# GpSimd's order in a routed expert stage: the gather for four tiles on ahead of the scatter-add of its round

### What does this kernel compute?

```python
# x (4, 512, 512), ctx_1024 (4, 512, 256)
x = x + tanh(g_xattn) * xattn(layernorm(x), ctx_1024)    # softmax(q k^T) of ctx, applied to layernorm(x)
x = x + tanh(g_ffn) * ffn(layernorm(x))

def ffn(X):                      # E = 8 experts, K = 2, DIM = 512, INTER = 352
    scores = sigmoid(X @ gate_w.T)
    _, idx = top_k(scores + router_bias, 2)
    w = take(scores, idx); w = w / sum(w)                # weights of the two chosen experts
    y[e] = (silu(X @ W1[e]) * (X @ W3[e])) @ W2[e]
    return sum over the chosen e of w * y[e] + shared(X) # shared: the same form, INTER = 704
```

### Which lines change?

GpSimd's loop over the first 32 rounds issues the gather for tile t+4 ahead of the add of tile t, where it stood behind it. The rounds after the 32nd, which have this order already, stay as they are, and so do all waits.

```diff
             for t in range(LT):
-                add_tile(t)
                 if t < LT - 1:
                     gather(t + 4)
+                add_tile(t)
             with ExitStack() as tail:
                 for t in range(LT, RT):
                     tail.enter_context(pool.If(n_used > t))
                     if t + 3 < RC:
                         gather(t + 3)
                     add_tile(t)
```

### What did one profiled run look like?

How to read it: one execution, slowest core, us unless ns; L and a number is a source line. 1 busy time by engine, 2 the same in 40 slices (tenths; PEclk the granted TensorE clock), 3 DMA queues, 4 the chain that set the end, 5 groups by cost and what they waited for, 6 DMA issues and landing times.

```text
span 616.6 us, 10967 instructions
## 1 busy us (share of the span) xinstructions
PE 575.5 (93%) x3250; PEld 521.2 (85%) x3251; DVE 308.9 (50%) x673; ACT 233.3 (38%) x471; POOL 177.2 (29%) x170
## 2 busy tenths in 40 slices
PE   6888999999999999998979799999999999999993
PEld 5677898889889899987868699988999898999992
DVE  2877754665443415579573244444444444444442
ACT  3776443536211311111101245444454444544542
POOL 2696400010030060000003034343434443344332
PEclk8799999999999969999989899999999999999997
DMA  8981200002031150002332445747444665434443
GB/s 308 408 295 68 90 15 1 1 35 92 12 137 44 54 195 2 1 0 88 129 146 67 144 110 95 204 84 214 77 92 87 196 159 137 88 68 72 93 76 52
DMA packets 21520, 65.31 MB, mean 106 GB/s; under 512 B 2672, under 2 KB 2928, under 8 KB 20592
## 3 DMA queue, kind: packets, MB, share of 16 engines
q0 software_dynamic: 10432, 27.46, 20.9%
q1 hardware_dynamic: 11056, 37.44, 16.5%
HBM read 46.28 MB, written 18.61 MB: 105 GB/s over the span
## 4 chain that ended last, share of the span: by engine, by line
PE 70%; DMA 10%; DVE 6%; POOL 5%; issue 4%; ACT 2%; SPq 0%; ACTq 0%; POOLq 0%; DVEq 0%
PE bank L1104 44%; PE bank L1136 19%; DMA out<-ysb,row_idx 5%; DMA xs<-xn_dram,row_idx 4%; PE bank L1126 3%; PE bank L1276 2%; PE bank L1111 2%; POOL ring_l L501 2%; POOL out L554 2%; DMA gate_in<-gates 1%; DVE acc L790 1%; DVE st L810 1%; PE bank L1258 1%; ACT ysb L732 1%; DVE tile_hot L996 0%
## 5 line engine op out<-in xcount | busy, mean ns | idle before, releaser
L554 POOL DMA_INDIRECT out<-ysb,row_idx x37 | 70.9, 1917 | 153.6 <-ACT ysb L732 131.3
L1104 PE MATMUL bank<-ring_h,xT_h 128*128 x304 | 102.8, 338 | 5.0 <-issue 3.5
L1104 PE MATMUL bank<-ring_l,xT_h 128*128 x304 | 99.0, 326 | 0.0
L1104 PE MATMUL bank<-ring_h,xT_l 128*128 x304 | 98.7, 325 | 0.0
L1136 PE MATMUL bank<-ring_h,gT_h 128*128 (+3 forms) x207 | 83.2, 402 | 9.2 <-DVE gT_l L783 9.2
L1104 PE MATMUL bank<-ring_h,xTs_h 128*128 128x352 f32 (+2 forms) x272 | 91.7, 337 | 0.0
L1104 PE MATMUL bank<-ring_h,xTs_l 128*128 128x352 f32 (+2 forms) x272 | 88.7, 326 | 0.0
L1104 PE MATMUL bank<-ring_l,xTs_h 128*128 128x352 f32 (+2 forms) x272 | 88.6, 326 | 0.0
L1136 PE MATMUL bank<-ring_l,gT_h 128*128 (+3 forms) x207 | 82.2, 397 | 0.0
L1136 PE MATMUL bank<-ring_h,gT_l 128*128 (+3 forms) x207 | 82.1, 397 | 0.0
L536 POOL DMA_INDIRECT xs<-xn_dram,row_idx x40 | 39.6, 991 | 112.1 <-DVEq L1054 100.2
(11 more groups left out here) (187 smaller groups left out, 965.1 us busy)
## 6 DMA issues: line engine op xcount, KB each, us to landing
raw_l<-wall SPq DMA_DIRECT2D x7, 2196.0 KB, 8.3
raw_l<-wall SPq DMA_DIRECT2D x12, 549.0 KB, 9.6
ring_h<-wall POOLq DMA_DIRECT2D x12, 549.0 KB, 6.8
acc<-x SPq DMA_DIRECT2D x4, 1024.0 KB, 11.9
xn_dram<-rows SPq DMA_DIRECT2D x16, 256.0 KB, 2.0
out<-acc SPq DMA_DIRECT2D x4, 1024.0 KB, 5.3
ctx_f<-ctxT SPq DMA_DIRECT2D x4, 512.0 KB, 7.1
xs<-xn_dram,row_idx POOLq DMA_INDIRECT x40, 4.2
```

The costliest lines, as they stand in the source:

```text
L554: pool.indirect_dma_start(out, bass.IndirectOffsetOnAxis(row_idx[:, t:t + 1], 0), ysb[:, t % 2, :], None, compute_op=ALU.add).then_inc(s_a ...
L1104: o = t_.matmul(out, s, m, start=(n == 0), stop=(n == 3 * len(pairs) - 1))
```

### How long did it take before?

| | before |
|---|---|
| time, median of 3 | 621.5 us (618.29 to 621.91) |
| profiled execution: time | 618.4 us |
| profiled execution: span | 616.6 us |
| granted TensorE clock, mean | 0.972 |
| TensorE matmuls busy | 575.5 us (93%) |
| VectorE busy | 308.9 us (50%) |
| ScalarE busy | 233.3 us (38%) |
| GpSimd busy | 177.2 us (29%) |
| gathers `xs<-xn_dram,row_idx`, x40 | 991 ns each on GpSimd, 4.2 us from issue to landing (median) |
| adds `out<-ysb,row_idx`, x37 | 1917 ns each on GpSimd |

### What happened to the run time?

The kernel now needs 0.85% less time.

| | before | after |
|---|---|---|
| time, median of 6 | 620.52 us (618.02 to 621.91) | 614.87 us (613.38 to 615.38) |
| profiled execution: time | 618.4 us | 613.38 us |
| profiled execution: span | 616.6 us | 611.6 us |
| transposes that waited for a gather | 4, 4.1 us | none |
| last add issued by GpSimd at | 607.52 us | 602.51 us |

The ratio is 0.9915, with a 95% interval of 0.9895 to 0.9934. The time fell by 5.65 us; 4.5 us were predicted, and the 614.87 us lie in the range. Between the two profiled executions the difference is 5.0 us. Of the four timed executions of the kernel that moves the gather in four single rounds, two took 634.7 us at a lower mean granted clock (0.958 and 0.961, where the other two had 0.972); these two are not used, why they were longer is not known, and no ratio is given.

The account below looks back on a forecast made before the run. The prediction took TensorE to set the pace where the change acts, held up by four late gathers. Removing four stalls of 1.13 us gave 621.5 - 4.5 = 617.0 us, with a range of 614.0 to 620.0.

Parts of the forecast that it names:

- That TensorE sets the pace and a late gather stops it: Routed stage: TensorE paces rounds of 6.72 us and is held up only four times by unlanded gathered tiles, 4.1 us.
- That a gather may stay slow and still be in time: GpSimd's queue: the gather starts about 6.7 us earlier, may still take 6 us or more, and all four stalls go.
- That nothing behind would take the gain back: Path behind the stalls: no slack absorbs them, as adds wait for copies and copies for TensorE; 4.5 us gained.
- slow adds, through the two copy buffers: Adds beside weight loads: a faster TensorE could wait for copies, at worst ending 4.5 us slower, at 626.0 us; held unlikely.
- The size of a stall, and the base: Routed stage: one stall costs 1.13 us, four cost 4.5 us, taken from a base of 621.5 us.

### Why was the prediction right, and where it fell short?

**The main cause.** Four gathered tiles reached SBUF too late for their transpose, each beside a weight load, and TensorE, which sets the pace, waited. Issued one round earlier, the gathers of these tiles start some 3 us ahead of the load and land after 4.1 to 4.4 us. The gathers that now stand beside the loads are as slow as the old ones (6.6 us at worst, both times), but they are for the next tile and have a round to spare. The trace before has four such waits, 4.1 us, and the trace after has none. The lead of the kernel after grows by 1.10, 1.56, 1.37 and 1.00 us at these four places and nowhere else, 5.03 us, and the profiled executions differ by 5.0 us. With the old order put back in just those four rounds of 31 the kernel took 620.44 us against 620.06 for the one before: the whole gain was gone and four waits of 4.2 us were back.

**That TensorE sets the pace and a late gather stops it: right.** With three extra pairs of loads at other rounds, the kernel before had seven waits in place of four and took 625.22 us; the changed kernel with the same loads had none and took 615.37 us, 9.85 us less. The Trainium skill, in "DMA: Bandwidth & Descriptors", section "Issuing engines are not separate DMA queues", says that DMAs started by SyncE and by GpSimd run on the same 16 engines and interleave. The trace agrees: before the change SyncE's load starts at 392.32 us, and GpSimd's gather from 395.91 lands after 6.20 us in place of the median 4.2.

```profile
392.32 0.33 SPq L414 DMA_DIRECT2D raw_l<-wall  x1
```

**That a gather may stay slow and still be in time: right, but at another tile.** It was argued that one round, 6.7 us, of lead covers some 2 us of lateness. The gather for the first stalled tile went from 395.91 us to 388.97 us, which put it ahead of the load: it landed after 4.3 us, and its transpose ran at 401.18 us without a wait. The slow landing passed to the next tile, whose gather from 395.85 us took 6.2 us and was needed only at 407.93 us. There the lead did what was argued.

**That nothing behind would take the gain back: right.** It was feared that slow adds, through the two copy buffers, would stop a faster TensorE. GpSimd did wait for an add more often, 8 times for 4, but at the first load the second add after the slow one waited for its copy again (413.70 us), and no wait of TensorE for a copy shows. The end of the program moved by as much as the lead that was left behind the last stall: the last add went from 607.52 to 602.51 us.

**The size of a stall, and the base: where the number was off.** The forecast of 617.0 us was 2.1 us above the 614.87 measured. Of this 1.0 us is the base: 621.5 was the median of three executions of the kernel before, and that of six is 620.52. The rest is the gain. Its sum was 4 x 1.13 = 4.5 us, with one stall, read from the chain, taken for all four. They measured 1.10, 1.56, 1.37 and 1.00, 5.03 us. The total of the waits could have told it: 4.1 us of idle time, and behind a wait the four matmuls of a transposed tile take 0.66 us in place of 0.44, so 4.1 + 4 x 0.22 = 5.0 us. The medians differ by 5.65 us; the interval of the ratio allows 4.1 to 6.5 us, and whether other executions of the kernel before stalled for longer than the profiled one stays open.

**What the prediction had not seen.** It treated the move as one round of lead for each gather by itself. It is also a matter of what stands in front of a gather in GpSimd's program. An add that waits for a slow add holds every gather behind it. With the order changed in only one round at each load, the stalled tile was in time and the next one late by up to 2.9 us, held behind an add that waited (8.52 us at the first load). The kernel took 622.54 and 624.67 us where the one before took 620.06, and 25 rounds of its trace took 177.45 us in place of 173.30. With two rounds changed, the second at the load, the next tile was late by at most 0.8 us and the time was 617.12 us against 619.36. The full change has neither trouble. A gather is still held behind the waiting add, until 404.12 us at the first load, but it is for a tile that is transposed only at 414.67 us; and as every round has the new order, two gathers in a row stand nowhere beside a load. The Trainium skill, same page, section "Anatomy of one DMA — SWDGE (gpsimd) path", states that DMA engines do not wait on semaphores and that any such wait happens on the issuing sequencer before dispatch. The traces agree: with one round changed at each load, GpSimd's next gather begins only after the waiting add has been issued (408.13 after 406.25 us).

### What carries over to other kernels?

Count a prefetch's slack against its landing in the worst place, beside the large loads, and not against its median; here, in the old order, 4.2 us would have fitted and 6.2 did not. On an engine that issues in order, put prefetches ahead of the transfers that wait, and do it in every round: where it was moved in part here, the lateness passed to the next tile, or two prefetches met the load. To price stalls, it was better here to take the total of their waits and add what each restart costs than to multiply the one that was looked at.

### What did the runs show that was not expected?

**With two gathers just ahead of a load, everything beside it was slower.** Where the order is changed in single rounds, two gathers follow each other directly. With the pair at 391.12 and 392.42 us and the load issued at 394.40, as with one changed round at each load, the two loads of that stretch landed after a median of 10.5 us and the slow add after up to 10.2 us; with the pair one round earlier, as with two changed rounds, they took 8.0 us and at most 8.1 us. The rows of the loads, with one changed round at each load and then with two (380 to 440 us; operation, engine, count, KB each, median us to landing):

```profile
raw_l<-wall SPq DMA_DIRECT2D x2, 2196.0 KB, 10.5
```
```profile
raw_l<-wall SPq DMA_DIRECT2D x2, 2196.0 KB, 8.0
```

Why the transfers of that pair should cost so much was not tried.

**A lower clock followed two of the longer stalls.** In the kernel before with the extra loads, one transpose waited 1.9 us, until 461.68 us. Then the granted clock fell. The stretches of its trace (us, busy time of each engine, then the clock, DMA share and GB/s):

```profile
454.00:462.00 8.00, 6.08 (x35) 5.33 (x34) 3.42 (x7) 3.20 (x6) 3.97 (x4) 0.99 0.80 205
462.00:466.00 4.00, 4.00 (x18) 3.96 (x17) 0.05 (x1) 0.00 (x0) 0.00 (x1) 0.59 0.52 119
466.00:470.20 4.20, 4.20 (x26) 3.74 (x25) 2.46 (x3) 2.59 (x4) 0.98 (x1) 1.00 0.00 0
```

At 0.59 most of that stretch ran at the lower of the two levels, 1.2 GHz. The round from 461.68 to 470.20 us took 8.52 us, where the one behind an ordinary stall took 6.94 (410.62 less 403.68, with the old order put back in four rounds): 1.6 us more, on top of the wait. That is about what the forecast for the three extra pairs of loads had missed (3.8 us forecast, 5.2 measured in the medians), but it is read from one execution, the slowest of five. In the kernel with three changed rounds from each load on, the clock stood at 0.50 from 428 to 432 us, behind a wait of 5.1 us. It is not fixed by the length of the wait alone: with one changed round at each load, a wait of 2.9 us was followed by a round of 6.95 us (442.39 to 449.34) at a clock of 1.00. What decides it stays open.
